# Decoder layer on one core: the output weights' wait moved, and the weight products between the two attentions reordered

### Which function is being tuned?

```
x = x + self_attention(layernorm(x))            # ends in out @ Wo
q_big  = (layernorm(x) @ Wq.T per head) @ w_kc_q     # per head h
q_r    = q_big @ W_qr[h];   k_r = kv_rope @ W_kr[h]
attn   = softmax(q_r @ k_r.T)
ctx_c  = attn @ kv_rope
out    = (ctx_c @ w_kc_kv[h].T, heads side by side) @ Wo.T
x = x + out;   x = x + moe(layernorm(x))
```

### Which lines change?

The wait for the output weights moves from before the first self step into the first projection. The copies of two of the eight key blocks go from VectorE to ScalarE, the second half of the query weights' low part is made before the queries' low part, and Exp's table is asked for earlier. The first u products go into the last self step. Between the attentions the f products give way to the context's transposes, the rows' transposes follow in two halves, and the a products and their transposes use other banks. The f products come in three pieces: two pairs after the first cross queries, four pairs in the first cross step and two in the second. The load of the experts still waits for the last of them.

The diff, with the list of semaphores and the old place of `fold_u` left out:

```diff
@@ -414,11 +414,27 @@
             def project(b, dst):
 
                 pe.wait_ge(s["o_out"], 2 * b + 2)
+                if b == 0:
+                    pe.wait_ge(s["wo_in"], 16)
                 for q in range(2):
                     for grp in range(2):
                         mm = nc.tensor.matmul(dst[:, q * D:(q + 1) * D], oT[:, grp, q * P:(q + 1) * P],
                                               wo[:, grp, :], start=grp == 0, stop=grp == 1)
                 mm.then_inc(s["wo_mm"], 1)
+
+            sides = [(i, slice(64 * i, 64 * i + 64)) for i in range(2)]
+
+            def fold_u(n):
+
+                for pair in range(4 * n, 4 * n + 4):
+                    for i, rows in sides:
+                        nc.tensor.matmul(bank[6 + n][rows, pair % 4 * P:(pair % 4 + 1) * P], wqr_a[:, 2 * pair + i, :],
+                                         wkcq_a[:, 2 * pair + i, :], start=pair % 4 == 0, stop=False, tile_position=(0, 64 * i))
+                for pair in range(4 * n, 4 * n + 4):
+                    for i, rows in sides:
+                        mm = nc.tensor.matmul(bank[6 + n][rows, pair % 4 * P:(pair % 4 + 1) * P], wqr_b[rows, pair, :],
+                                              wkcq_b[rows, pair, :], start=False, stop=pair % 4 == 3, tile_position=(64 * i, 64 * i))
+                mm.then_inc(s["fu_mm"], 1)
 
             def self_step(b, u):
                 g = 4 * b + u
@@ -427,7 +443,6 @@
                     pe.wait_ge(s["qw_lo"], 2)
                 if g == 8:
                     pe.wait_ge(s["kpe_out"], 2)
-                    pe.wait_ge(s["kn_out1"], 6)
                 nope_scores(b, u)
                 rotary_scores(b, 2 * u)
                 rotary_scores(b, 2 * u + 1)
@@ -454,7 +469,7 @@
                     pe.wait_ge(s["v_out"], 8)
                     keys_nope(1, 0, (4, 5))
                 if g == 1:
-                    pe.wait_ge(s["kn_out1"], 6)
+                    pe.wait_ge(s["kn_out2"], 2)
                 if g >= 1:
                     turn(2 * g - 2)
                 if more:
@@ -465,6 +480,10 @@
                     if u == 3:
                         need(pe, s["o_out"], 2 * b + 1)
                     rotary_queries(2 * g + 3)
+                if not more:
+                    pe.wait_ge(s["fold_in"], 128)
+                    pe.wait_ge(s["q_rot_mul"], B * HP)
+                    fold_u(0)
                 if g >= 1:
                     turn(2 * g - 1)
 
@@ -484,24 +503,9 @@
             values_made(0)
             pe.wait_ge(s["qa_lo"], 2)
             pe.wait_ge(s["kpe_cos"], 4)
-            pe.wait_ge(s["wo_in"], 16)
             for b in range(B):
                 for u in range(4):
                     self_step(b, u)
...
-                mm.then_inc(s["fu_mm"], 1)
 
             def fold_pairs(pairs, banks, weight, moving, sem):
                 for n, pair in enumerate(pairs):
@@ -511,9 +515,6 @@
                     if n % 2 == 1:
                         mm.then_inc(s[sem], 1)
 
-            pe.wait_ge(s["fold_in"], 128)
-            pe.wait_ge(s["q_rot_mul"], B * HP)
-            fold_u(0)
             pe.wait_ge(s["q_nope"], B * HP // 2)
             pe.wait_ge(s["o_out"], 2 * B - 1)
             fold_u(1)
@@ -529,42 +530,33 @@
             turn(B * HP - 1)
             of_wkckv = lambda pair, i: wkckv[:, 2 * pair + i, :]
             of_v = lambda pair, i: v_f[:, i, pair, :]
-            fold_pairs(range(0, 4), (2, 3), of_wkckv, woT, "ff_mm")
+            pe.wait_ge(s["ctx_rope"], 2)
+            for half, dst in ((0, 2), (1, 3)):
+                for t in range(4 * half, 4 * half + 4):
+                    mm = nc.tensor.transpose(bank[dst][:, t % 4 * P:(t % 4 + 1) * P],
+                                             kv2[:, t, :, :].rearrange("p a n -> p (a n)"), ident)
+                mm.then_inc(s["kvt_mm"], 1)
             values(B - 1, 1)
             inverse_rows(2 * B - 1)
             pe.wait_ge(s["fv_out"], 2)
             fold_pairs(range(0, 2), (6,), of_v, wq, "fa_mm")
             project(B - 1, bank[5])
             fold_pairs(range(2, 4), (7,), of_v, wq, "fa_mm")
-            fold_pairs(range(4, 8), (0, 1), of_wkckv, woT, "ff_mm")
-
-            pe.wait_ge(s["ctx_rope"], 2)
-            for half, dst, of in ((0, 4, ("p_out", 2 * B * HP)), (1, 2, ("ff_out", 1))):
-                pe.wait_ge(s[of[0]], of[1])
-                for t in range(4 * half, 4 * half + 4):
-                    mm = nc.tensor.transpose(bank[dst][:, t % 4 * P:(t % 4 + 1) * P],
-                                             kv2[:, t, :, :].rearrange("p a n -> p (a n)"), ident)
-                mm.then_inc(s["kvt_mm"], 1)
-            pe.wait_ge(s["ff_out"], 2)
+            fold_pairs(range(4, 8), (0, 1), of_v, wq, "fa_mm")
+
+            pe.wait_ge(s["kvt_out"], 2)
+            transpose_rows(1, (4, 2, 5, 3), 0, 4)
             pe.wait_ge(s["x2_out"], B)
-            fold_pairs(range(4, 8), (3, 5), of_v, wq, "fa_mm")
-
-            pe.wait_ge(s["fa_out"], 2)
-            pe.wait_ge(s["ff_out"], 4)
-            transpose_rows(1, (6, 7, 0, 1))
-
-            for n, dst in enumerate((4, 2, 3, 5)):
+            transpose_rows(1, (4, 2, 5, 3), 4, 4)
+
+            for n, dst in enumerate((4, 7, 0, 1)):
                 if n == 0:
-                    pe.wait_ge(s["kvt_out"], 2)
-                if n == 2:
-                    pe.wait_ge(s["fa_out"], 4)
+                    pe.wait_ge(s["xt_out"], 5)
+                pe.wait_ge(s["fa_out"], n + 1)
                 for c in range(4):
                     mm = nc.tensor.transpose(bank[dst][:, c * P:(c + 1) * P],
                                              aT_f[:, 2 * n + c // 2, c % 2 * P:(c % 2 + 1) * P], ident)
                 mm.then_inc(s["fat_mm"], 1)
-            pe.wait_ge(s["xt_out"], 8)
-            pe.wait_ge(s["fat_out"], 4)
-
 
             def cross_queries(n):
 
@@ -626,20 +618,35 @@
                 pe.wait_ge(s["cq_out"], g + 1)
                 for j in range(2):
                     cross_scores(b, 2 * u + j, j)
+                if g == 1:
+                    pe.wait_ge(s["ff_out_even"], 1)
+                    pe.wait_ge(s["ff_out"], 2)
                 if g >= 1:
                     cross_turn(g - 1, 0)
                 if g + 1 < 4 * B:
                     cross_queries(g + 1)
+                if g == 0:
+                    fold_pairs(range(2, 6), (4, 5), of_wkckv, woT, "ff_mm")
                 if u == 2 and b > 0:
                     cross_project(b - 1, range(HP), [bank[7][:, q * D:(q + 1) * D] for q in range(2)])
                 if g >= 1:
                     cross_turn(g - 1, 1)
+                if g == 1:
+                    fold_pairs(range(6, 8), (7,), of_wkckv, woT, "ff_mm")
+                if g == 2:
+                    pe.wait_ge(s["ff_out"], 3)
                 if g >= 2:
                     if u == 2:
                         need(pe, s["x3_out"], b)
                     cross_values(g - 2)
 
+            pe.wait_ge(s["fat_out_even"], 1)
             cross_queries(0)
+            pe.wait_ge(s["fat_out_odd"], 1)
+            fold_pairs(range(0, 2), (7,), of_wkckv, woT, "ff_mm")
+            pe.wait_ge(s["xt_out"], 8)
+            pe.wait_ge(s["fat_out_even"], 2)
+            pe.wait_ge(s["fat_out_odd"], 2)
             for b in range(B):
                 for u in range(4):
                     cross_step(b, u)
@@ -932,13 +939,10 @@
                 maxima(2 * u + 1, n + 1)
                 if u == 2 and b > 0:
                     residual(b, bank[7][:, :])
-                if g == 1:
-                    for i in range(2):
-                        keys_nope_out(1, 2 + i, 4 + i, 8)
+                if u % 2 == 1 and g > 1:
+                    heads_scaled((g - 3) // 2)
                 if more:
                     rope_queries(after_next, n + 2)
-                if u % 2 == 1 and g > 1:
-                    heads_scaled((g - 3) // 2)
                 if more:
                     rope_queries(after_next + 1, n + 3)
                 if g == 0:
@@ -949,8 +953,8 @@
             keys_cos(1)
             rope_queries(1, 1)
             keys_sin(1)
+            rest_of_qw(QW // 2, QW)
             rest_of_qa(1)
-            rest_of_qw(QW // 2, QW)
             dve.wait_ge(s["qw_lo"], 2)
             for b in range(B):
                 for u in range(4):
@@ -963,25 +967,27 @@
                 dve.wait_ge(s[mms], count)
                 nc.vector.tensor_copy(dst, src).then_inc(s[outs], 1)
 
-            for n in range(2):
-                fold_out(u_f[:, 4 * n:4 * n + 4, :], bank[6 + n][:, :].rearrange("p (h n) -> p h n", h=4), "fu_mm", n + 1, "fu_out")
+            u_out = lambda n: fold_out(u_f[:, 4 * n:4 * n + 4, :], bank[6 + n][:, :].rearrange("p (h n) -> p h n", h=4), "fu_mm", n + 1, "fu_out")
+            u_out(0)
             inverses(2 * B - 1)
+            u_out(1)
+            layer_norm_stats(0, 6)
```

(48 more changed lines are left out.)

### What did one profiled run look like?

How to read it: one execution, slowest core, us unless ns; L and a number is a source line. 1 busy time by engine, 2 the same in 40 slices (tenths; PEclk the granted TensorE clock), 3 DMA queues, 4 the chain that set the end, 5 groups by cost and what they waited for, 6 DMA issues and landing times.

```text
span 470.2 us, 9839 instructions
## 1 busy us (share of the span) xinstructions
PE 424.8 (90%) x3144; PEld 325.8 (69%) x3145; DVE 312.2 (66%) x927; ACT 282.0 (60%) x830; POOL 88.0 (19%) x98
## 2 busy tenths in 40 slices
PE   8939799999998998899899989989978999999991
PEld 6416667768776766677777867867736888888870
DVE  4734667776765666888478468657587777767750
ACT  2624689788877455777368367544516666666540
POOL 3521122122211000000000000000021454545532
PEclk9977899999999999999999999999889999999997
DMA  7980000000000039920000000000300323332321
GB/s 267 421 356 3 1 1 2 2 1 2 1 1 3 1 137 431 426 82 0 1 23 1 1 22 1 1 22 2 112 16 21 58 45 48 53 56 45 56 35 22
DMA packets 10949, 32.69 MB, mean 70 GB/s; under 512 B 1440, under 2 KB 6944, under 8 KB 9376
## 3 DMA queue, kind: packets, MB, share of 16 engines
q1 hardware_dynamic: 7072, 26.95, 14.5%
q0 software_dynamic: 3840, 5.25, 6.8%
HBM read 27.21 MB, written 4.98 MB: 68 GB/s over the span
## 4 chain that ended last, share of the span: by engine, by line
PE 73%; DVE 9%; DMA 7%; ACT 6%; issue 3%; POOL 0%; ACTq 0%; DVEq 0%; SPq 0%; POOLq 0%
PE bank L735 11%; PE bank L755 7%; PE bank L607 6%; PE bank L617 6%; PE bank L596 6%; PE bank L584 6%; PE bank L575 5%; PE bank L378 4%; DMA xn<-in_wo 4%; PE bank L388 4%; PE bank L370 3%; ACT cp L1365 2%; PE bank L400 2%; PE bank L744 2%; ACT cp L1275 2%
## 5 line engine op out<-in xcount | busy, mean ns | idle before, releaser
L1275 ACT ACTIVATE cp<-cp,s_neg 128x128 f32<-128x128 f32 (+1 forms) x128 | 56.9, 450 | 29.4 <-DVE s_neg L915 29.4
L1365 ACT ACTIVATE cp<-bank,s_neg 128x256 f32<-128x256 f32 x128 | 60.4, 496 | 23.2 <-DVE s_neg L990 23.2
L1153 DVE TENSOR_TENSOR w_part<-moe_w,w_part 128x1024 fp32r<-128x1024 f32 x40 | 48.8, 1221 | 26.3 <-ACT w_part L1435 25.5
L735 PE MATMUL bank<-w_part,xgT 128*128 128x512 f32 x240 | 60.3, 399 | 0.9 <-DVE xgT L1167 0.9
L915 DVE CUSTOM_DVE_ANT_0 cp<-bank,cf 128x128 f32<-128x128 f32 (+1 forms) x128 | 37.0, 353 | 25.4 <-PE bank L378 25.2
L735 PEld LDWEIGHTS bank<-w_part,xgT 128*128 128x128 f32 x240 | 43.6, 188 | 9.8 <-DVE xgT L1167 1.2
L1435 ACT CAST w_part<-moe_w 128x1024 fp32r x40 | 41.6, 1042 | 13.3 <-issue 11.3
L990 DVE TENSOR_REDUCE s_neg<-bank 128x2 f32<-128x512 f32 x64 | 41.0, 683 | 9.9 <-PE bank L584 9.4
L1519 POOL TENSOR_TENSOR q_sb<-q_sb,work 128x256 f32<-128x256 f32 x32 | 23.1, 728 | 96.2 <-DVE work L889 96.1
L1562 POOL DMA_INDIRECT out<-y_sb,put_row x20 | 31.7, 1585 | 38.8 <-DVE y_sb L1174 32.8
L755 PE MATMUL bank<-moe_w,hT 128*128 x160 | 37.9, 380 | 0.8 <-ACT hT L1453 0.8
(11 more groups left out here) (204 smaller groups left out, 850.0 us busy)
## 6 DMA issues: line engine op xcount, KB each, us to landing
moe_w<-in_moe SPq DMA_DIRECT2D x8, 1536.0 KB, 18.9
wq<-in_wq SPq DMA_DIRECT2D x1, 2048.0 KB, 15.8
woT<-in_woT SPq DMA_DIRECT2D x1, 2048.0 KB, 21.4
cp<-in_wq_all SPq DMA_DIRECT2D x1, 1280.0 KB, 8.6
x_sb<-in_x SPq DMA_DIRECT2D x4, 256.0 KB, 4.9
wkcq_a<-in_wkcq_a SPq DMA_DIRECT2D x1, 1024.0 KB, 11.7
out<-x_sb SPq DMA_DIRECT2D x4, 256.0 KB, 2.2
xn_dram<-xn SPq DMA_DIRECT2D x4, 256.0 KB, 2.9
```

The lines of the kernel that those rows point to most:

```text
L735: mm = nc.tensor.matmul(bank[5 * j + i][:, :], xgT[:, px, k, :], w_part[:, j, pw, cols], start=k == n == 0, stop=k == KC - 1 and n == 2)
L1153: nc.vector.tensor_tensor(w_part[:, j, 1, cols], moe_w[:, bass.ds(e, 1), cols].rearrange("p a n -> p (a n)"), w_part[:, j, 0, cols].bitcas ...
L1275: mm = nc.scalar.activation(p_sb[:, pair % 4, i, blk], p_sb[:, pair % 4, i, blk], ACT.Exp, bias=s_neg[:, pair, k:k + 1], scale=-1.0, accum ...
L1365: mm = nc.scalar.activation(cp[:, pair % 4, i, q * N:(q + 1) * N], bank[2 * (pair % 2) + i][:, q * N:(q + 1) * N], ACT.Exp, bias=s_neg[:, ...
```

### How fast was the old version?

| | |
|---|---|
| median of 3 runs (lowest to highest) | 471.75 us (469.96 to 473.35) |
| the profiled execution: its time / its span | 472.01 us / 470.2 us |
| busy: TensorE products, VectorE, ScalarE, GpSimd | 424.8, 312.2, 282.0, 88.0 us |
| mean granted TensorE clock | 0.972 |
| TensorE's busy tenths in 40 slices | 8939799999998998899899989989978999999991 |
| granted clock in 40 slices | 9977899999999999999999999999999889999997 |

### What was expected?

TensorE, busy for 90% of the span, was taken to bound the kernel. About 10 us early plus about 4.5 us in the middle, 14.5 us off 471.75, gave 457.3 us; predicted 457.5 us, between 453.5 and 462.5.

### Faster or slower?

The kernel now needs 4.0% less time.

The changed kernel takes 452.9 us (451.7 to 453.82, four runs), against 471.06 us for the kernel before in the same comparison: a ratio of 0.960, interval 0.9564 to 0.9635. That is 18.2 us less.

The account below looks back on a forecast made before the run.

Parts of the forecast that it names:

- the middle: Between the attentions: first u products into the last self step, f products moved into the first cross steps; about 4.5 us gained.
- the early part: Before and in the first self steps: output-weights wait 7.3, full clock 1.5, first turn 1; about 10 us gained.
- charge of 1.2 us: First cross steps: cost of f products coming back there, with three more ScalarE copies in a stage that waits on ScalarE.
- the about 4 us that the prediction read: First cross steps: TensorE waits about 4 us in all, 1.34 us of it for one set of queries.
- the clock behind it: Self attention's start: without the idle stretch, full clock instead of 0.71 for ten microseconds, worth about 1.5 us.
- the first turn: Self attention, at 51.52 us: its wait for two VectorE copies goes as ScalarE makes them; a further 1 us.
- The strongest way to the other side: Long cross stage: clock falls from 0.98 to about 0.90, adding some 12 us; f products unhidden, 3.8 us; about 472 us.

### Why was the prediction too cautious?

The forecast was 457.5 us, between 453.5 and 462.5; the kernel takes 452.9 us. The direction and the largest part were right, the gain of 14.5 us was too small against 18.2 us. Part by part it is further off than that: one part of 4.0 us was missing, the middle was 2.3 us too small and the early part some 2.5 us too large. That these errors partly cancel, so that the time ends only 0.6 us outside the range, is luck.

**The main cause of the outcome** is the wait for the output weights that stood ahead of self attention. TensorE stood idle 7.54 us for a load that nothing used until the first projection. With this wait moved alone the kernel before went from 471.88 to 463.6 us; with it put back alone the changed kernel went from 452.9 to 459.88 us. That is 7 to 8.3 us of the 18.2. The other two parts are 6.8 us between the attentions, read from traces (6.1 us of idle time of TensorE closed, and 0.7 us less busy time), and 4.0 us of waits closed in cross attention, shown in traces and by moving one instruction alone in both kernels.

**The step that failed: a piece of the diff was left out of the sum.** VectorE's addition of the cross residual moved ahead of a copy of turned probabilities. The prediction named no term for it, though the waits of TensorE before had 4.1 us, three times 1.4 us, for just this addition. The copy waits for a turn that TensorE makes behind the projection, while the addition needs the projection alone. Ahead of the copy it starts 0.35 us behind the start of that turn, behind the copy 1.68 us, and TensorE waits for it. Moved alone in the kernel before, it gave 3.8 us by the medians (472.25 to 468.48 us; 1.0 to 4.8 us by the interval); undone alone in the changed kernel, it cost 5.3 us at the median and brought exactly the 4.1 us of waits back. The stretch of the cross stage that holds it took 127.06 to 127.08 us in the three traces with the addition late and 123.08 to 123.10 us in the five with it early.

**A term mis-sized: the stretch between the attentions.** Forecast was about 4.5 us: the first cross queries some 5.5 us earlier, less a charge of 1.2 us for the weight products f (w_kc_kv with Wo) and their copies inside the first cross steps (the difference is 4.3). Measured were 6.8 us. The charge of 1.2 us was an error of method: the two steps took 14.49 us before and 14.48 us with the products. With four of the eight pairs put ahead of the steps, the scores started 1.73 us later and the steps still took 14.50 us. So their length is not set by TensorE's work, which was 11.80, 14.48 and 12.82 us of busy time in these three cases; TensorE had 2.7 us to spare there, and not the about 4 us that the prediction read. ScalarE had room too: its waits for the first maxima of the two steps went from 1.94 and 2.02 us to 1.19 and 1.54 us with the copies ahead of them. Ahead of the cross stage more came than forecast: the first queries started 7.0 us earlier behind the last self step's scores (25.22 us against 32.17), and the first cross scores 6.8 us. In that stretch TensorE's idle time of 3.4 us (waits of 1.47, 0.33, 0.87 and 0.68 us) fell to nothing; the other 3.4 us are less busy time, 2.8 us of them f products that moved behind it. The first u products (W_qr with w_kc_q) account for 1.3 us in a trace with them put back, 18.30 against 17.00 us, but the times of that kernel, 452.92 us at the median, do not resolve it.

**The early sum came out in one pair of traces, and only there.** About 10 us was forecast: 7.3 for the wait, 1.5 for the clock behind it, 1 for the first turn. The first term held, the first scores started 7.07 us earlier. The other two seemed to hold, as the stretch from the first to the fourth step's scores shrank from 25.76 to 23.21 us. But it took 24.21 us in another trace with the wait in its old place, and 24.66, 26.42 and 26.61 us in three traces with the early code of the changed kernel. Full clock, expected once the idle stretch was gone, did not come: it fell in the third step, to 0.75 between 44.49 and 51.26 us. For the same products TensorE was busy 19.56 us in that stretch at a mean clock of 0.93, and 22.43 us at 0.81. The first turn's wait of 2.37 us went, but the next turn waits 1.99 us. At the same mean clock, 0.92 to 0.93, the stretch took 24.21 and 24.23 us with the old copies and 23.21 us with the new ones; that is the only sign of the 1 us, from single executions. By the times 18.2 less 6.8 and 4.0, about 7.4 us, is left for the whole early part.

**The strongest way to the other side did not come about.** It needed a clock lowered from 0.98 in the long cross stage, and f products that are not hidden. The granted clock was 1.00 from the third step's turn to the last values, before and after, TensorE's busy time there was 121.59 us in both, and the f products cost nothing in the steps.

The two traces differ by 20.3 us and the medians by 18.2 us. Behind the fourth self step every stretch repeats within 0.1 us in the eight traces wherever its code is the same, up to the last cross values; the trace after has the shortest early stretch of the four with its early code. So the 9.7 us that this pair shows early are those of a lucky execution and not the typical gain.

### What carries over to other kernels?

Read the diff hunk by hunk against the list of waits before summing: a small hunk here, four lines moved by one, held 4 us, and its wait stood in the list by name. Where a stage does not get shorter when TensorE's work in it shrinks, work put into TensorE's waits there costs nothing until those waits are full, as they are now in these two steps (14.48 us busy of 14.48); compare the length of the stage and not its busy time. A wait belongs at the first use of what it guards: a wait or a late-ready copy set ahead of ready work holds everything behind it on that engine. And before a sum is called right by one pair of traces, look at how much the same stretch varies between executions of the same code.

### What did the runs show of the hardware?

The clock of TensorE fell once or twice in the first 64 us of every profile, also where no long idle stretch stood ahead of it. The granted clock in windows of 4 us, 1.00 being 2.4 GHz and 0.50 the level of 1.2 GHz:

| window starts at (us) | 28 | 32 | 36 | 40 | 44 | 48 | 52 | 56 |
|---|---|---|---|---|---|---|---|---|
| before | 0.82 | 0.50 | 0.50 | 0.90 | 1.00 | 0.88 | 0.70 | 1.00 |
| changed | 1.00 | 1.00 | 1.00 | 1.00 | 0.68 | 0.89 | 1.00 | 1.00 |
| before, wait moved alone | 1.00 | 1.00 | 1.00 | 0.94 | 0.63 | 1.00 | 1.00 | 1.00 |
| changed, wait put back | 1.00 | 0.53 | 0.62 | 1.00 | 1.00 | 1.00 | 0.59 | 0.56 |
| changed, residual late | 1.00 | 1.00 | 1.00 | 1.00 | 0.53 | 0.62 | 1.00 | 1.00 |
| changed, four f pairs ahead | 1.00 | 0.80 | 0.50 | 0.84 | 1.00 | 0.57 | 1.00 | 1.00 |
| changed, first u products back | 1.00 | 0.87 | 0.50 | 0.77 | 1.00 | 0.58 | 0.99 | 1.00 |
| before, residual moved alone | 1.00 | 0.50 | 0.64 | 1.00 | 1.00 | 1.00 | 1.00 | 1.00 |

The kernel with four f pairs ahead differs from the changed kernel only far behind this stretch, at 160 us, and yet had its low clock at another place, and its fourth step's scores came 26.61 us after the first ones, against 23.21 us, with TensorE busy 22.43 us against 19.56. So the low clock varies between executions by some 3 us of time, and that is why changes of 1 to 2 us are read here from the traces' intervals and not from single times, and why no such change can be read from this one stretch. The Trainium skill, in "TensorE: Matmul & The Clock Gate", Part 1, says that the throttled state is the default and activity releases it, and that the number of slow products at a kernel's start differs from run to run of the same kernel. These profiles show the same kind of variation inside the kernel: among four kernels whose code for self attention's first steps is the same, the low stretch begins in the window at 32 us in two and in that at 44 us in the other two. No run here shows the default state. In the changed kernel the clock fell behind waits as short as 1.61 and 1.99 us.
